# Two attention phases with a work order per slot, and two routed-expert phases with 63 tiles and four spare row sets

## The chip, the cores and the metric

The kernel runs on one core of one Trainium2 chip. The metric is the device time of one execution in microseconds (us). The kernel before took 5871.18 us as the median of three runs (5855.35 to 5877.53). The profile comes from a further execution of the same program, which took 5851.84 us; its profiled span, from the first to the last instruction, is 5850.0 us.

## The reference

The program is a macaron of two transformer layers over `x` of 2 x 2048 tokens with 256 channels, everything in float32:

```
x = x + 0.5 * L0_ffn(layernorm(x))      # 64 experts, top 8 of grouped scores, capacity 256, shared expert
x = x + L0_attn(layernorm(x))           # 16 heads of 16, ALiBi slopes, causal
x = x + 0.5 * L0_ffn(layernorm(x))
x = x + 0.5 * L1_ffn(layernorm(x))      # 32 experts, top 1, shared expert
x = x + L1_attn(layernorm(x))           # differential attention: two softmax maps per head, causal
x = x + 0.5 * L1_ffn(layernorm(x))
```

Both attentions compute exact softmax weights:

```
L0:  y = softmax(q k^T / 4 + slope * (key - query), causal) v
L1:  y = (softmax(q1 k1^T / 4) - lambda_head * softmax(q2 k2^T / 4)) v   # both causal
     then each head's 32 outputs are normalised and multiplied by Wc
L1_ffn routed part: tokens sorted by expert; per expert silu(x Wg) * (x Wu) Wd
```

## The kernel before, in words

The phases run one after the other; the names that the profile shows begin with a letter for the phase: `a` and `c` are the two L0 feed-forward blocks, `b` the L0 attention, `d` and `f` the two L1 feed-forward blocks, `e` the L1 attention. Within them `n` is the normalisation, `r` the routing with the shared expert, `e` the routed experts, `p` the projections, `a` the attention core, `o` the output product. The change touches `ba` and `ea` (attention cores) and `de` and `fe` (routed experts of L1), and in passing `dn`, `fn`, `dr`, `fr`.

**Attention core** (`attention_phase`). The work is cut into steps of four head maps: 8 steps in `ba` (4 heads each), 16 in `ea` (2 heads with two maps each). A step has 40 units: a unit is a block of 512 queries against a tile of 128 keys (`UNITS`; the four query blocks have 4, 8, 12 and 16 key tiles). The last four units of a query block are diagonal (units 0 to 3, 8 to 11, 20 to 23, 36 to 39). A unit has four slots, one per head map, so a step has 160 slots. All five engines walk the same written list, `step_order`, with these entries:

- `B`: the scores of one slot, keys by queries, on TensorE (line 1617) into one of four PSUM banks `psB`; ScalarE takes the exponential into the ring `pr` of four units (line 1715). The subtraction of the row maximum is part of this product: three rows of the query operand `qx` hold the negative maximum in three bf16 levels.
- `V`: the product of a unit's four weight tiles with the values (line 1634, float32, four column groups of 32), two units behind the scores.
- `A`: one of 144 items that compute row maxima in advance: a score product queries by keys on TensorE (line 1594), for a diagonal tile a second small product that adds the mask (line 1597), and a reduction on VectorE (line 1733). They go through a ring `psA` of three PSUM banks. 78 of the items belong to the step that comes next and so need that step's operands.
- `L` and `M`: the maxima of a group of query tiles are split in three levels on VectorE, transposed on TensorE (line 1603), copied, and stored into `qx` by four DMAs that GpSimd issues (line 1551). The scores of query blocks 0, 2 and 3 wait for their group (`s_m`).
- `K`: VectorE inverts the previous step's row sums. `C` (only `ea`): one float32 product per query block (line 1641) that subtracts the second map from the first, copied by VectorE (line 1769) and stored by SyncE.

The causal mask of the scores is applied in `ba` by a second product on TensorE for each diagonal slot (line 1620) and in `ea` by GpSimd, which zeroes the upper triangle of a diagonal unit's weights after the exponential (line 1563).

SyncE's queue in a step carries, in this order: the previous step's sums out and back as columns (`sums_out`); the queries and values of the next step (`load`, 14 plus 1 DMAs); the inverse sums out and back, spread over partitions (`inverses_in`, 1 plus 4 DMAs); the results. GpSimd issues the 14 key loads of the next step after unit 1 (`ba`) or 3 (`ea`), and multiplies the previous step's outputs by the inverse sums (`scaled`, line 1556) after unit 14, for which it waits until the inverse sums have landed. The first `A` item of the next step, in slot 76, waits for all of that step's query and key loads:

```
                            if d and not arrived:
                                arrived = True
                                pe.wait_ge(s_lq[1 - s], 16 * nld * (use + 1))
                                pe.wait_ge(s_lk[1 - s], 16 * nld * (use + 1) + 16 * lk0[1 - s])
```

The query loads of a step are made of DMAs that read 16 rows with 3, 2 or 1 copies (`load_queries`, the copies as a leading dimension of the source).

**Routed experts of L1** (`experts1_phase`). Tokens are grouped by expert in tiles of 128; the number of tiles is fixed at 64, and unused rows of a tile point at 128 spare rows behind the real ones. Per tile SyncE loads three weight matrices (512 KB each, ring of 4), GpSimd gathers the rows six tiles ahead and, when ScalarE has copied a result, scatters it to `routed`. Before a scatter GpSimd waits until the one before has landed, since two tiles may both write the spare rows:

```
                    if n or run:

                        pool.wait_ge(s_o[(n - 1) % NY1], o0 + 16 * ((n - 1) // NY1 + 1))
```

Of the kernel before, what the change touches and what calls it, by code (L numbers as in the profile page):

```python
# [34 lines left out]
NS1 = T // P + E1  # L35
# [26 lines left out]
def rings_of(eng, count, body, ring=RING, start=0):  # L62

    i0, i1 = start // ring, count // ring
# [6 lines left out]
    for u in range(ring):  # L73
        body(count - ring + u, u, i1, None, ring - u)
# [76 lines left out]
def norm_phase(nc, name, x, stats, xnT, ident, rows=None, width=0, gate=None, E=0, logits=None, loads=(), s_w=None):  # L151
# [3 lines left out]
    with Scope(nc, name) as sc:  # L155
# [20 lines left out]
        with nc.Block() as block:  # L176

            @block.sync
            def _(sp):
# [4 lines left out]
                if rows is not None:  # L184
                    sp.wait_ge(s_zero, 1)
                    sp.dma_start(rows[DUMMY:DUMMY + P, :], zero[:, 0:width]).then_inc(s_zrow, 16)
# [9 lines left out]
                    sp.wait_ge(s_zrow, 16)  # L196
# [294 lines left out]
def slot_table(nc, dve, c, R, t1, t2, idx, NCOL):  # L491
# [7 lines left out]
    c.link(nc.vector.scalar_tensor_tensor(t1, t1, R["dummy"][:, 0:1], t2, ALU.subtract, ALU.mult))  # L499
    c.link(nc.vector.tensor_scalar(idx, t1, R["dummy"][:, 0:1], None, ALU.add))  # L500
# [308 lines left out]
def route1_phase(nc, name, D, C, x, xnT, logits, rows, eid, idx, dest, wg, wu, wd, s_w):  # L809
# [3 lines left out]
    with Scope(nc, name) as sc:  # L813
# [14 lines left out]
                 iota=C["iota_h"], code=C["code"], dummy=C["dummy"], pf=sc.sb("pf", [P, NT]),  # L828
# [82 lines left out]
def experts1_phase(nc, name, D, C, x, stats, rows, routed, eid, idx, ident, s_g, s_o, run):  # L911
# [3 lines left out]
    g0, o0 = run * 16 * (NS1 // RING), run * 16 * (NS1 // NY1)  # L915
    FC = F1 // P
    with Scope(nc, name) as sc:
# [23 lines left out]
        with nc.Block() as block:  # L941

            @block.sync
            def _(sp):
# [9 lines left out]
                for u in range(NY1):  # L954
                    sp.wait_ge(s_o[u], o0 + 16 * (NS1 // NY1))
# [6 lines left out]
            def _(pool):  # L962
                bound = pool.to_reg(T + P - 1)
# [11 lines left out]
                for n in range(NS1):  # L975
# [14 lines left out]
            def _(pe):  # L990
# [34 lines left out]
                down(NS1 - 1, RING - 1, None)  # L1025

            @block.scalar
            def _(act):
# [5 lines left out]
                def copy_result(n, u, k, first):  # L1034
                    act.wait_ge(s_y, n + 1)
                    if first is None or first >= 4:
                        act.wait_ge(s_o[u % 4], o0 + 16 * (quarter(k, u) - 1))
# [13 lines left out]
                copy_result(NS1 - 1, RING - 1, NS1 // RING, None)  # L1051

            @block.vector
            def _(dve):
                def scale(n, u, k, first):
                    dve.wait_ge(s_g[u], g0 + 16 * k)
# [239 lines left out]
M_LATER, K_AT, C_AT = 6, 10, 23  # L1296
RING_KINDS, NRING = ("A", "M", "C"), 3
NEXP = 4
LOAD_AT, SCALE_AT = (1, 3), 14


def step_order(two_maps, with_prev, with_next):
# [4 lines left out]
    at = {}  # L1307
    put = lambda slot, *e: at.setdefault(slot, []).append(e)

    def spread(d, items, slots):  # L1310
        total, weights = sum(COST[i] for i in items), sum(_WEIGHT[s] for s in slots)
        where, done, passed = 0, 0, _WEIGHT[slots[0]]
        for i in items:
            while done * weights > passed * total and where < len(slots) - 1:
                where += 1
                passed += _WEIGHT[slots[where]]
            put(slots[where], "A", (d, i))
            done += COST[i]
            if i in KIND_LAST:
                k = KIND_LAST.index(i)  # L1320
                put(slots[where], "L", (d, k))
                put(slots[where] + M_LATER, "M", (d, k))

    spread(0, range(CUT, NA), range(NEXT_AT))
    if with_next:
        spread(1, range(CUT), range(NEXT_AT, NSLOT))
    if with_prev:
        put(HV * K_AT, "K", 0)
        if two_maps:
            for Q in range(QB):  # L1330
                put(HV * (C_AT + 2 * Q), "C", Q)
    order = []
    for n in range(NSLOT):
        j, hh = n // HV, n % HV
        order.append(("B", (j, hh)))
        if hh == 2 and (j >= 2 or with_prev):
            order.append(("V", j - 2))
        order += at.get(n, [])
# [46 lines left out]
def attention_phase(nc, name, D, C, OP, vd, yT, sums, sgn, maps, MR, s_m, st0, s_lk, lk0, s_first, run):  # L1385
# [9 lines left out]
    with Scope(nc, name) as sc:  # L1395
# [28 lines left out]
        NK = len(KINDS)  # L1424

# [31 lines left out]
        def released(order, slots, earlier, earlier_slots, st):  # L1457
# [3 lines left out]
            for d, o, banks in ((-1, earlier, earlier_slots), (0, order, slots)):  # L1461
                n = -sum(k == "A" for k, _ in o) if d else 0
                for k, a in o:
# [10 lines left out]
                    else:  # L1474
                        last[bank] = (s_yn, (at - 1) * QB + a + 1)
            return out

# [4 lines left out]
        with nc.Block() as block:  # L1482

            @block.sync
            def _(sp):
# [25 lines left out]
                def result_out(st, s, Q):  # L1511
                    if two:
                        sp.wait_ge(s_yn, st * QB + Q + 1)
                        sp.dma_start(yT[ds(st * YR, YR), Q * BLK:(Q + 1) * BLK], yo[0:YR, Q % 2, :]).then_inc(s_yo[Q % 2], 16)
# [6 lines left out]
                def body(st, s, use, prev, nxt, before):  # L1521
                    if prev:
                        sums_out(st - 1, 1 - s, use + s - 1)
                    if nxt:
# [3 lines left out]
                    if prev:  # L1528
                        inverses_in(st - 1, 1 - s, use + s - 1)
# [16 lines left out]
            def _(pool):  # L1546
# [19 lines left out]
                def body(st, s, use, prev, nxt, before):  # L1566
                    for k, a in step_order(two, prev, nxt):
# [21 lines left out]
            def _(pe):  # L1589
# [16 lines left out]
                def scores(j, hh, st, s, first):  # L1606
# [5 lines left out]
                    if n >= NEXP or not first:  # L1612
# [3 lines left out]
                    slot = exp_slot(n)  # L1616
                    last = nc.tensor.matmul(psB[:, slot, off:BLK], kx[0:KB, s, hh, kt * P:(kt + 1) * P],  # L1617
                                            qx[0:KB, s, hh, Q * BLK + off:(Q + 1) * BLK], start=True, stop=two or r < 0)
                    if r >= 0 and not two:
# [4 lines left out]
                def values(j, st, s):  # L1624
# [3 lines left out]
                    if two and j in DIAGONAL:  # L1628
# [63 lines left out]
                if two:  # L1692
                    for Q in range(QB):
                        pe.wait_ge(s_ar, steps * NA)
                        pe.wait_ge(s_mT, steps * NK)
                        pe.wait_ge(s_yn, (steps - 1) * QB + max(Q - NRING + 1, 0))
# [539 lines left out]
```

## Time and profile before

| stretch of the profiled execution (us) | length | PE busy | DVE busy | ACT busy | POOL busy | PEclk |
|---|---|---|---|---|---|---|
| profiled execution as a whole, 5851.84 (span 5850.0) | 5850.0 | 4976.3 | 3405.7 | 2567.2 | 1846.9 | 0.915 |
| `ba`, 831.60 to 1762.70 | 931.10 | 885.21 | 715.15 | 615.10 | 144.68 | 0.96 |
| `de`, 2693.50 to 3086.30 | 392.80 | 360.65 | 64.16 | 81.20 | 132.29 | 0.96 |
| `ea`, 3306.10 to 5119.10 | 1813.00 | 1753.83 | 1482.53 | 1223.25 | 459.80 | 0.98 |
| `fe`, 5435.90 to 5824.60 | 388.70 | 359.21 | 65.08 | 81.20 | 132.47 | 0.97 |

The busy time of PE (TensorE's matmuls) overlaps itself, since a matmul's end is drawn after the next has begun; what a matmul costs the engine is read from the distance between two starts. PEclk is the share of the full clock that was granted. A window of the trace gives the same sums for any stretch, and a row of the timeline gives start, length, engine, line, operation, and in brackets how long the engine had been idle and what ended that.

### The profile page before, as it was taken

The page shows a single profiled execution, that of the slowest core. Times are in us where ns is not written, and L with a number is a line of the kernel's source. Part 1 is how long each engine was busy: PE and PEld are TensorE (multiplying, and loading weights), DVE is VectorE, ACT ScalarE, POOL GpSimd, SP SyncE. Part 2 cuts the span into 40 slices and gives each one's busy share as a digit, 9 for nine tenths or more (in the row PEclk, how much of TensorE's full clock was granted, in tenths as well). Part 3 has the DMA queues.
Part 4 walks back from the last instruction along what each step waited for, and adds up shares of the span by engine and source line. Part 5 has one row for each costly group of instructions (what it writes and reads, how often), then busy time and mean ns, then how long its engine had stood idle before and what let it go on. Part 6 is the DMA issues. An engine that isn't in the chain of part 4 may idle for free. (4 is left out here: it accounts for less than half of the span.)

```text
span 5850.0 us, 82564 instructions
## 1 busy us (share of the span) xinstructions
PE 4976.3 (85%) x28956; PEld 2669.9 (46%) x28960; DVE 3405.7 (58%) x6353; ACT 2567.2 (44%) x5102; POOL 1846.9 (32%) x1808
## 2 busy tenths in 40 slices
PE   6566389999997566499996999999999999879897
PEld 3455233333334455357992333333333333245896
DVE  7512478887756721241118788888888888553111
ACT  2311127666672311132224176776776776622221
POOL 2388511112101288533331022222222222104332
PEclk9777789999998688699998899999999999989998
DMA  3477571223303277615985521122122122130798
GB/s 106 113 150 149 118 201 31 58 45 64 68 18 104 75 158 149 143 41 192 319 291 175 142 46 42 41 65 49 40 67 46 41 67 46 23 104 1 270 328 264
DMA packets 501495, 650.54 MB, mean 111 GB/s; under 512 B 147710, under 2 KB 358846, under 8 KB 496478
## 3 DMA queue, kind: packets, MB, share of 16 engines
q1 hardware_dynamic: 368126, 492.26, 27.4%
q0 software_dynamic: 133056, 154.15, 13.3%
q8 instruction: 191, 3.13, 0.2%
q14 instruction: 122, 1.00, 0.1%
HBM read 484.79 MB, written 160.01 MB: 110 GB/s over the span
## 5 line engine op out<-in xcount | busy, mean ns | idle before, releaser
L1733 DVE TENSOR_REDUCE ea_mx<-ea_psA 128x1 f32<-128x512 f32 (+3 forms) x2304 | 1373.4, 653 | 239.8 <-PE ea_psA L1594 145.0
L1715 ACT ACTIVATE ea_pr<-ea_psB 128x512 f32<-128x512 f32 (+3 forms) x2560 | 1198.6, 535 | 563.4 <-PE ea_psB L1617 553.6
L1594 PE MATMUL ea_psA<-ex_kx,ex_qx 99*128 99x512 bf16 (+3 forms) x2560 | 867.6, 357 | 18.3 <-DVE ea_mx L1733 12.6
L1617 PE MATMUL ea_psB<-ex_qx,ex_kx 99*128 99x512 bf16 (+3 forms) x2560 | 845.4, 349 | 0.0
L1733 DVE TENSOR_REDUCE ba_mx<-ba_psA 128x1 f32<-128x512 f32 (+3 forms) x1152 | 686.4, 653 | 153.2 <-PE ba_psA L1594 103.5
L1715 ACT ACTIVATE ba_pr<-ba_psB 128x512 f32<-128x512 f32 (+3 forms) x1280 | 602.1, 536 | 297.8 <-PE ba_psB L1620 154.9
L1634 PE MATMUL ea_psO<-ea_pr,ea_vx 128*32 128x512 f32 (+3 forms) x5120 | 602.1, 542 | 22.3 <-POOL ea_pr L1563 15.8
L1594 PEld LDWEIGHTS ea_psA<-ex_kx,ex_qx 99*128 99x128 bf16 x2560 | 249.7, 98 | 549.7 <-DVE ea_mx L1733 426.1
L1594 PE MATMUL ba_psA<-bx_kx,bx_qx 108*128 108x512 bf16 (+3 forms) x1280 | 444.7, 365 | 7.3 <-PEq L1148 3.7
L1617 PE MATMUL ba_psB<-bx_qx,bx_kx 108*128 108x512 bf16 (+3 forms) x1280 | 427.1, 351 | 19.5 <-DMA bx_qx<-ba_mT 19.1
L1617 PEld LDWEIGHTS ea_psB<-ex_qx,ex_kx 99*128 99x128 bf16 x2560 | 246.2, 98 | 307.9 <-ACT ea_pr L1715 140.9
L1563 POOL TENSOR_SCALAR_AFFINE_SELECT ea_pr<-ea_pr 128x512 f32<-128x512 f32 x256 | 162.5, 637 | 629.0 <-ACT ea_pr L1715 628.8
L1634 PE MATMUL ba_psO<-ba_pr,ba_vx 128*32 128x512 f32 (+3 forms) x2560 | 301.4, 543 | 2.1 <-ACT ba_osb L1705 2.1
L1551 POOL DMA_DIRECT2D ex_qx<-ea_mT x192 | 106.6, 563 | 483.5 <-DVE ea_mT L1755 482.7
L1594 PEld LDWEIGHTS ba_psA<-bx_kx,bx_qx 108*128 108x128 bf16 x1280 | 126.1, 99 | 282.0 <-DVE ba_mx L1733 209.2
L716 POOL DMA_INDIRECT acc<-ce_y,c_idx x128 | 204.7, 1599 | 43.8 <-issue 36.0
L716 POOL DMA_INDIRECT acc<-ae_y,a_idx x128 | 204.4, 1597 | 43.7 <-issue 35.7
L1634 PEld LDWEIGHTS ea_psO<-ea_pr,ea_vx 128*32 128x32 f32 x5120 | 102.0, 108 | 243.8 <-ACT ea_pr L1715 181.2
L1597 PE MATMUL ea_psA<-all_cb 128*128 128x128 bf16 x1024 | 205.0, 224 | 0.0
L793 DVE TENSOR_TENSOR ae_h<-ae_sg,ae_psH 128x256 f32<-128x256 f32 x64 | 26.9, 421 | 300.5 <-ACT ae_sg L774 300.5
L793 DVE TENSOR_TENSOR ce_h<-ce_sg,ce_psH 128x256 f32<-128x256 f32 x64 | 26.9, 421 | 298.6 <-ACT ce_sg L774 298.6
L1617 PEld LDWEIGHTS ba_psB<-bx_qx,bx_kx 108*128 108x128 bf16 x1280 | 124.3, 99 | 145.0 <-ACT ba_pr L1715 59.8
(529 smaller groups left out, 8169.0 us busy)
## 6 DMA issues: line engine op xcount, KB each, us to landing
de_wg<-in_L_rg SPq DMA_DIRECT2D x64, 512.0 KB, 4.6
de_wu<-in_L_ru SPq DMA_DIRECT2D x64, 512.0 KB, 5.8
de_wd<-in_L_rd SPq DMA_DIRECT2D x64, 512.0 KB, 7.4
fe_wg<-in_L_rg SPq DMA_DIRECT2D x64, 512.0 KB, 4.6
fe_wu<-in_L_ru SPq DMA_DIRECT2D x64, 512.0 KB, 5.7
fe_wd<-in_L_rd SPq DMA_DIRECT2D x64, 512.0 KB, 7.3
ae_w<-in_L_w SPq DMA_DIRECT2D x64, 384.0 KB, 3.8
ce_w<-in_L_w SPq DMA_DIRECT2D x64, 384.0 KB, 3.8
```

The lines of the kernel that those rows point to most:

```text
L716: nc.gpsimd.indirect_dma_start(out=acc[a], out_offset=column(n, a), in_=y[:, n % RING, a, :], in_offset=None, bounds_check=bound, oob_is_e ...
L793: nc.vector.tensor_tensor(h[:, u % 2, :], sg[:, u % 2, :], psH[:, u % 2, 1, :], ALU.mult).then_inc(s_hh, 1)
L1551: pool.dma_start(qx[MR:MR + 3, s, hh, t0 * P:(t0 + tc) * P].rearrange("l (t q) -> l t q", q=P), mT[hh * 3 * tc:(hh + 1) * 3 * tc, k, :]).t ...
L1563: nc.gpsimd.affine_select(own, own, [[0, HV], [1, P]], ALU.is_ge, 0.0, base=0, channel_multiplier=-1).then_inc(s_pm, 1)
L1594: last = nc.tensor.matmul(psA[:, slot, at:at + n], qx[0:KB, s, hh, t * P:(t + 1) * P], kx[0:KB, s, hh, k:k + n], start=True, stop=not diag)
L1597: last = nc.tensor.matmul(psA[:, slot, at + n - P:at + n], C["identb"], C["maskA"], start=False, stop=True)
L1617: last = nc.tensor.matmul(psB[:, slot, off:BLK], kx[0:KB, s, hh, kt * P:(kt + 1) * P], qx[0:KB, s, hh, Q * BLK + off:(Q + 1) * BLK], start ...
L1634: last = nc.tensor.matmul(psO[hh * VW:(hh + 1) * VW, off:BLK], vx[:, s, kt, vcol:vcol + VW], pr[:, j % 4, hh, off:BLK], start=(kt == 0), s ...
L1715: nc.scalar.activation(pr[:, j % 4, hh, off:BLK], psB[:, exp_slot(n), off:BLK], ACT.Exp).then_inc(s_exp, 1)
L1733: v.tensor_reduce(out, src, AX.X, ALU.max).then_inc(s_ar, 1)
```

## The change

1. L1 experts: 63 tiles, which is the most that 4096 tokens in 32 groups can fill; the ring helper takes counts that are no multiple of 8. The unused rows of tile n point at spare set n mod 4 (four sets of 128 rows), and the wait of a scatter for the one before is removed. The normalisation zeroes four spare sets with four DMAs where there was one.
2. `ba` masks the weights of all diagonal units on GpSimd, as `ea` did; the mask product on TensorE stays only for the head with the steepest slope (16 slots in each of two steps).
3. `ea` subtracts the maps in two pairs per step: two products write the two halves of one PSUM bank, one VectorE copy takes both.
4. The order: the number of `A` items after each slot and the slots of the `V` products are written out per phase; `M` comes 7 slots after `L` (6 before); `K` after unit 5 (10 before); `C` after slots 90 and 117 (92, 100, 108 and 116 before).
5. SyncE sends the inverse sums ahead of the next step's loads. GpSimd issues the key loads after unit 3 in both phases and scales after unit 12.

```
-NS1 = T // P + E1
+NS1 = (T - E1) // P + E1
+SPARE1 = 4
...
                 if rows is not None:
                     sp.wait_ge(s_zero, 1)
-                    sp.dma_start(rows[DUMMY:DUMMY + P, :], zero[:, 0:width]).then_inc(s_zrow, 16)
+                    for at in range(DUMMY, rows.shape[0], P):
+                        sp.dma_start(rows[at:at + P, :], zero[:, 0:width]).then_inc(s_zrow, 16)
...
                     pool.wait_ge(s_yc, n + 1)
-                    if n or run:
-
-                        pool.wait_ge(s_o[(n - 1) % NY1], o0 + 16 * ((n - 1) // NY1 + 1))
                     nc.gpsimd.indirect_dma_start(
...
-M_LATER, K_AT, C_AT = 6, 10, 23
+K_AT = 5
...
-LOAD_AT, SCALE_AT = (1, 3), 14
+LOAD_AT, SCALE_AT = 3, 12
+MAXIMA_AFTER = (
+          ("21110101201001002210020011212013001302100000300200130110111121111100210301100021"
+          "21110211020200102020211111301120022101020010031111111111201211012210110003200100"),
+          ("21110100012010021110022001232011101201210010100111120110111211003021110030101112"
+          "02011103021001030010211102202112002121001020321021021020111031100210020101130000"))
+VALUES_AFTER = ((2, 6, 9, 12, 17, 21, 27, 31, 35, 36, 40, 45, 51, 52, 59, 61, 65, 70, 72, 77,
...
+M_LATER = (7, 7)
+MERGE_AFTER = (90, 117)
...
+        def steep(st, hh):
+            return not two and SLOPES[(st * HV + hh) % NHEAD] * P > 80
...
                     if prev:
                         sums_out(st - 1, 1 - s, use + s - 1)
+                        inverses_in(st - 1, 1 - s, use + s - 1)
                     if nxt:
                         if prev:
                             sp.wait_ge(s_av, st * NU)
                         load(st + 1, 1 - s)
-                    if prev:
-                        inverses_in(st - 1, 1 - s, use + s - 1)
...
-                        if two and j in DIAGONAL:
+                        if j in DIAGONAL:
                             masked(j, st)
-                        if j == LOAD_AT[two] and nxt:
+                        if j == LOAD_AT and nxt:
...
-                    if r >= 0 and not two:
+                    if masking:
                         last = nc.tensor.matmul(psB[:, slot, off:off + P], C["identb"], C["maskB"],
                                                 start=False, stop=True)
...
-                def difference(Q, st, s, slot):
+                def difference(pair, st, s, slot):
                     pe.wait_ge(s_z, st)
-                    nc.tensor.matmul(psA[0:YR, slot, 0:BLK], C["merge"], rec[:, 1 - s, Q * BLK:(Q + 1) * BLK],
-                                     start=True, stop=True).then_inc(s_af, 1)
+                    for r in range(2):
+                        Q = 2 * pair + r
+                        last = nc.tensor.matmul(psA[r * YR:(r + 1) * YR, slot, 0:BLK], C["merge"],
+                                                rec[:, 1 - s, Q * BLK:(Q + 1) * BLK], start=True, stop=True)
+                    last.then_inc(s_af, 1)
```

## Rows read from the trace of the kernel before

**Rows 1.** Windows: A:B length, busy PE, PEld, DVE, ACT, POOL, PEclk, DMA share, GB/s.

```profile
984.60:1654.10 669.50, 647.03 (x4628) 251.10 (x4626) 537.67 (x979) 462.51 (x984) 114.47 (x162) 0.98 0.28 58
3457.10:5001.40 1544.30, 1510.66 (x10012) 535.17 (x10013) 1298.38 (x2353) 1071.14 (x2296) 409.18 (x602) 1.00 0.22 51
...
4342.80:4451.30 108.50, 107.45 (x721) 38.17 (x718) 92.46 (x169) 76.55 (x164) 29.27 (x43) 1.00 0.22 52
...
2706.00:3071.70 365.70, 355.52 (x2667) 335.55 (x2666) 62.85 (x125) 79.78 (x189) 122.08 (x118) 0.99 0.92 310
```

**Rows 2.** Chain of work that ended last, in `fe`: start, length, what.

```profile
5452.68 2.05 PE fe_psG L1017 x16
...
5585.44 1.79 PE fe_psG L1017 x16
...
5590.96 1.79 PE fe_psG L1017 x16
...
5813.17 2.42 DMA routed<-fe_y,f_idx
...
5816.35 2.44 DMA routed<-fe_y,f_idx
```

**Rows 3.** Waits in `de`: who waited for whom, total us, times, longest.

```profile
POOL routed L985 <- DMA routed<-de_y,d_idx: 197.1, 57, 5.4
```

**Rows 4.** Timeline of PE in `ba`: start, length, line, idle before.

```profile
1044.24 0.22 PE L1620 MATMUL ba_psB<-all_cb 128*128 128x128 bf16 x1
1044.30 0.38 PE L1594 MATMUL ba_psA<-bx_kx,bx_qx 108*128 108x512 bf16 x1
```

**Rows 5.** Costliest groups: busy, mean ns, idle before, what ended it.

```profile
L1634 PE MATMUL ea_psO<-ea_pr,ea_vx 128*32 128x512 f32 (+3 forms) x5120 | 602.1, 542 | 22.3 <-POOL ea_pr L1563 15.8 <-ACT ea_osb L1705 6.5
```

**Rows 6.** Waits in `ba`.

```profile
PEld ba_psB L1617 <- DMA bx_qx<-ba_mT: 21.5, 9, 7.2
```

**Rows 7.** Timeline of POOL in `ba`, step from 1314.5: the maxima store.

```profile
1329.24 2.25 POOL L1551 DMA_DIRECT2D bx_qx<-ba_mT  x4
```

**Rows 8.** Timeline of PE in `ea`, step from 4342.8.

```profile
4354.78 0.38 PE L1617 MATMUL ea_psB<-ex_qx,ex_kx 99*128 99x512 bf16 x1
...
4390.79 0.22 PE L1594 MATMUL ea_psA<-ex_kx,ex_qx 99*128 99x128 bf16 x1
...
4408.10 1.07 PE L1641 MATMUL ea_psA<-ea_rec,all_cf 128*64 128x512 f32 x2
4409.10 0.39 PE L1617 MATMUL ea_psB<-ex_qx,ex_kx 99*128 99x512 bf16 x1
```

**Rows 9.** Timeline of DVE, then of POOL, in the same step of `ea`.

```profile
4369.23 0.54 DVE L1760 RECIPROCAL ea_sm<-ea_sm 128x64 f32<-128x64 f32 x1
...
4354.07 3.48 POOL L1381 DMA_DIRECT2D ex_kx<-lv  x6
...
4392.48 4.53 POOL L1556 TENSOR_TENSOR ea_rec<-ea_osb,ea_rec 128x2048 f32<-128x2048 f32 x1 [19.58 <-DMA ea_rec<-sums]
```

**Rows 10.** Timeline of SP in the same step of `ea`.

```profile
4351.34 4.60 SPq L1369 DMA_DIRECT2D ex_qx<-lv  x6
...
4370.09 0.35 SPq L1503 DMA_DIRECT2D sums<-ea_sm  x1
```

**Rows 11.** DMA issues: KB each, median us from issue to landing.

```profile
ea_rec<-sums SPq DMA_DIRECT2D x64, 256.0 KB, 4.6
...
ea_sm<-sums SPq DMA_DIRECT2D x16, 32.0 KB, 1.8
sums<-ea_sm SPq DMA_DIRECT2D x16, 32.0 KB, 16.9
...
ba_sm<-sums SPq DMA_DIRECT2D x8, 32.0 KB, 9.0
```

**Rows 12.** Start of `ea`: SP's first query load, then a window.

```profile
3306.47 4.11 SPq L1369 DMA_DIRECT2D ex_qx<-lv  x6
...
3322.00:3330.00 8.00, 5.70 (x19) 1.34 (x18) 7.58 (x17) 0.00 (x0) 0.00 (x0) 0.50 0.13 51
```

More of the change, by code:

```diff
@@ L911, in experts1_phase @@
 def experts1_phase(nc, name, D, C, x, stats, rows, routed, eid, idx, ident, s_g, s_o, run):
-    g0, o0 = run * 16 * (NS1 // RING), run * 16 * (NS1 // NY1)
+    uses = lambda ring, u: (NS1 - u + ring - 1) // ring
+    g0, o0 = ([run * 16 * uses(ring, u) for u in range(ring)] for ring in (RING, NY1))
     FC = F1 // P
@@ L1295 @@
 CUT = next(i for i in range(NA) if sum(COST[:i]) >= (1 - _OWN) * sum(COST))
-M_LATER, K_AT, C_AT = 6, 10, 23
+K_AT = 5
 RING_KINDS, NRING = ("A", "M", "C"), 3
 NEXP = 4
-LOAD_AT, SCALE_AT = (1, 3), 14
-def step_order(two_maps, with_prev, with_next):
[L1307 to L1332, printed above, removed]
+LOAD_AT, SCALE_AT = 3, 12
[5 more added lines that the diff above has]
+VALUES_AFTER = ((2, 6, 9, 12, 17, 21, 27, 31, 35, 36, 40, 45, 51, 52, 59, 61, 65, 70, 72, 77,
[3 rows of a table added]
+M_LATER = (7, 7)
+MERGE_AFTER = (90, 117)
+def step_order(two_maps, with_prev, with_next):
+    counts, where, later = MAXIMA_AFTER[two_maps], VALUES_AFTER[two_maps], M_LATER[two_maps]
+    items = [(0, i) for i in range(CUT, NA)] + [(1, i) for i in range(CUT)]
+    at, order = {}, []
     for n in range(NSLOT):
@@ L1335, in step_order @@
         order.append(("B", (j, hh)))
-        if hh == 2 and (j >= 2 or with_prev):
-            order.append(("V", j - 2))
-        order += at.get(n, [])
+        if n in where and (where.index(n) >= 2 or with_prev):
+            order.append(("V", where.index(n) - 2))
+        order += at.pop(n, [])
+        for _ in range(int(counts[n])):
+            d, i = items.pop(0)
+            if d and not with_next:
+                continue
+            order.append(("A", (d, i)))
+            if i in KIND_LAST:
+                k = KIND_LAST.index(i)
+                order.append(("L", (d, k)))
+                at.setdefault(min(n + later, NSLOT - 1), []).append(("M", (d, k)))
+        if with_prev and n == HV * K_AT:
+            order.append(("K", 0))
+        if with_prev and two_maps and n in MERGE_AFTER:
+            order.append(("C", MERGE_AFTER.index(n)))
     return order
@@ L1692, in _ @@
                 if two:
-                    for Q in range(QB):
+                    for pair in range(NPAIR):
                         pe.wait_ge(s_ar, steps * NA)
                         pe.wait_ge(s_mT, steps * NK)
-                        pe.wait_ge(s_yn, (steps - 1) * QB + max(Q - NRING + 1, 0))
-                        difference(Q, steps, steps % 2, (Q + NRL + NR) % NRING)
+                        pe.wait_ge(s_yn, (steps - 1) * NPAIR)
+                        difference(pair, steps, steps % 2, (pair + NRL + NR) % NRING)
             @block.scalar
@@ L1808, in _ @@
                     last = NR0 + NR1 + (steps - 2) * NR + NRL
-                    for Q in range(QB):
-                        difference(Q, steps, (Q + NRL + NR) % NRING, last + Q + 1)
+                    for pair in range(NPAIR):
+                        difference(pair, steps, (pair + NRL + NR) % NRING, last + pair + 1)
 def output_phase(nc, name, D, C, x, stats, yT, wo, scale, norm):
```

60 lines of the change are left out of this document (34 added, 26 removed), and 3 rows, old and new, of the table VALUES_AFTER.

## The prediction

> **What bounds the kernel now.** I read the windows by stage first. In the attention cores PE is busy nearly all of the time: six steps of `ba` take 669.5 us, 111.6 each, and 14 steps of `ea` 1544.3, 110.3 each, with PE idle for 3.7 and 2.4 us of a step; VectorE stands at 90 and 93 us of it, ScalarE at 77, GpSimd at 19 and 29 [rows 1]. One quiet step of `ea` takes 108.5 [rows 1]. So a TensorE instruction that goes shortens a step by its start-to-start cost, as long as VectorE's 93 us and the DMAs keep up. In `fe` the chain of waits is TensorE at one tile per 5.52 us (5585.44 to 5590.96) as long as nothing is late [rows 2]; what makes it late is GpSimd, which stands 197 us in `de` in waits for the scatter before and then gathers late [rows 3]. In `de` PE idles 10.2 of 365.7 us [rows 1].
>
> The sums below are made against the profiled 5851.84 us (a span of 5850.0 and 1.8 around it); the median of the runs, 5871.18, is 19.3 above, and I carry the difference over to it.
>
> **Routed experts: -37 us.** One tile less is 5.5 us in each phase, 11 in all, and that part is sure, since TensorE works through unused tiles like any other. The wait for the scatter before goes. In `fe` the second tile starts at 5452.68 and the last product ends where the result's copy starts, 0.47 us ahead of the scatter at 5813.17, so 360.0 us for 63 tiles, where 63 times 5.52 and a last product of 2 us are 350 [rows 2]: 10 us lost, and 10.2 in `de`. At the end two scatters follow each other, 2.4 us each, where one would be left: 3 us per phase [rows 2]. 11 + 20 + 6 = 37. Behind the removed wait stood the gathers; ScalarE still waits for the scatter four tiles back, over 20 us earlier, against 5 us of landing. What is late next is TensorE itself. The rate of DMA traffic doesn't rise above what it is where PE runs without gaps, so I see no new bound; ends: -11 (scatters still follow one another) and -40. The three further zeroing DMAs on SyncE and one more VectorE operation in the routing lie beside a shared expert that is bound by TensorE: nothing, at most 2 us.
>
> **`ba`, mask products: -28 us.** A mask product costs 0.06 us from its start to the next (1044.24 to 1044.30) [rows 4], not the 0.22 of its bar. 16 diagonal units x 4 slots x 8 steps are 512; 2 steps x 16 slots stay; 480 x 0.058 = 28. The work goes to GpSimd, 128 operations which in `ea` cost GpSimd 10 us a step beside 80 us of idle time, and lie between the exponential and a product two units (5 us) later. Where that cover is gone, `ea` shows the price: TensorE waited 15.8 us in 16 steps for masks [rows 5], 8 us for eight steps. I take nothing; ends 0 and +8.
>
> **`ba`, late maxima: -22 us.** The scores of query blocks 2 and 3 wait 21.5 us, up to 7.2 at once, for the maxima that GpSimd stores into `qx` [rows 6]. In the step from 1314.5 these stores were issued at 1329.24 straight behind 14 key loads [rows 7], and the second group stands behind `scaled`. With the key loads after unit 3 the first group is issued ahead of them, as in `ea`, where this wait doesn't occur; with `scaled` after unit 12 the second is free too. Ends 0 and -30, the latter with the slow clock that followed such gaps.
>
> **`ea`, pairs: -32 us.** One difference costs 1.00 us (4408.10 to 4409.10): two float32 passes [rows 8]. Two of them on separate halves of the columns should run side by side, as the four heads of `V` do on quarters. So each of 32 pairs (two in each of 16 steps) saves 1.0. Ends: -5 if they follow one another (only the changeover is saved) and -32. VectorE's 32 copies fewer lie beside TensorE: nothing.
>
> **`ea`, small waits: -22 us.** `V` waits 15.8 us for masks and 6.5 for the eviction of the result bank [rows 5]; the first comes where GpSimd has stood in `scaled` until 4392.48 and beyond [rows 9] and is late for unit 20. Ends 0 and -30.
>
> **Orders by hand: +10 us.** A new list has its own short waits; 0.45 us in each of 22 steps. Ends -10 and +40, from the 1.8 us that lie between the mean and the quiet step of `ea` [rows 1].
>
> **Loads behind the inverse sums: +40 us.** This is the step that can turn the sign. The 78 items of the next step start in slot 76, 48.0 us into the step (4390.79 against 4342.8) [rows 8], and need all queries and keys. Now the query loads are issued from 4351.34, 8.5 us in, and a 32 KB write queued behind them at 4370.09 lands only 16.9 us later, at 44.2 us [rows 10, 11]: they drain 35.7 us after the first issue, 4 us ahead of the need. In the changed queue two round trips come first. `K` follows slot 20 (4354.78, 12.0 us in) [rows 8]; VectorE's inversion ran at 4369.23, and the write left 0.9 us after it [rows 9, 10], so with VectorE 1 us behind TensorE the write is issued at 14 us. It lands after 1.8 us on a free queue or 9.0 beside key loads [rows 11], which run then (issued from 4354.07, 11.3 us in) [rows 9]; I take 5. Four broadcasts take 1.5 us to issue, so loads start at 20.5. Alone they last about 26: at the start of `ea` they are issued from 3306.47, and at 3322 to 3330 the DMA share is still 0.13, which is two of 16 engines [rows 12]; the tail ends near 3332.5. With 4.6 us of broadcasts ahead in the same queue [rows 11], less some overlap: 20.5 + 26 + 3.5 = 50 against 48, so 2 us late in each of 14 steps of `ea` and 6 of `ba` (same loads; need at slot 78 and 32 mask products sooner): +40. Ends: 14 + 1.8 + 1.5 + 26 = 43.3, in time, 0; and 14 + 9 + 1.5 + 35.7 = 60.2, 12 late, +240. I take the middle, as the nearest rows are those of the loads alone: the key loads have then mostly passed.
>
> The Trainium skill says why moving these loads hurts (DMA: Bandwidth & Descriptors, Rules for kernel authors): a leading zero-stride broadcast of c copies confines a DMA to at most c of the 16 engines. The share of 0.13 agrees with two engines for the loads of 2 and 3 copies. By that rule no other traffic's absence shortens them below the 26 us seen alone, and the third rival below stands.
>
> Sum: -37 - 28 - 22 - 32 - 22 + 10 + 40 = -91. 5851.8 - 91 = 5761 for a profiled execution, 5871 - 91 = 5780 for the median.
>
> **Rivals.**
>
> 1. The loads are in time (the write of the inverse sums lands in under 3 us): -131, 5740. For it: 1.8 us in `ea` today. Against: 9.0 us in `ba` beside key loads.
> 2. The halves of a bank don't run side by side: +27, 5807. For it: no 64-column products run so here. Against: `V` does it with 32 columns.
> 3. Loads far too late, the slower side: at slot 76 of each step TensorE stands for the queries. Each further us costs 20; the gain of 91 is used up at 6.5 us late and the run is 0.5% slower from 8. At 9.5 us, with 1 us per step lost to the half clock behind such a gap: +7.5 x 20 + 20 = +170 over the forecast, 5950. For it: 35.7 us of drain today, and SyncE issuing only after two landings. Against: today's drain shares the engines with key loads, which would be through.
> 4. A middle of that, 6 us late: +80, 5860, no change that can be told.
> 5. The change doesn't do what it says in the experts: scatters still land one after another: +26, 5806. Against: the queue takes gathers and loads beside them already.
>
> **How the numbers follow.** Forecast 0.45, rival 1 0.25, rival 2 0.08, rival 3 0.07, rival 4 0.08, rival 5 0.07. A measurement of this kernel tells 0.5%, 29 us, from no change. Faster: 0.45 + 0.25 + 0.08 + 0.07 = 0.85; same: 0.08; slower: 0.07. Range: from 5715, a little beyond rival 1 with the small waits at their better ends, to 5860, rival 4. Forecast's own range, with pairs and orders at their ends, is 5740 to 5820.
>
> **What would show it.** Per step: `ba` near 106 and `ea` near 108 us. PE's wait before the first maxima product of slot 76 (78 in `ba`), ended by a DMA into `qx`: near 2 us forecast, none rival 1, over 6 rival 3. The wait of the scores for `bx_qx<-ba_mT` gone. L1641's products in pairs about 1.1 us apart from start to next (2.0 in rival 2). L1620 with 32 instances. In `de` and `fe` 62 intervals of 5.52 and scatters that overlap. Wrong it would be if `ea`'s steps stay at 110 or more with PE idle at slot 76, or if VectorE, then at 91 of 106 us, is what PE waits for.

## The result and the profile after

The kernel with the change took 5908.35 us as the median of five runs (5904.69 to 5910.13), against 5871.18 before: a ratio of 1.0075, with a 95% interval of 1.0058 to 1.0091 (the two medians alone give 1.0063). It is slower by less than one per cent where I had forecast 1.6% faster, and it lies outside my range of 5715 to 5860 us.

By phase, from the two traces (first to last instruction):

| phase | before | after | difference |
|---|---|---|---|
| `ba` | 931.1 | 946.9 | +15.8 |
| `ea` | 1813.0 | 1882.6 | +69.6 |
| `de` | 392.8 | 367.5 | -25.3 |
| `fe` | 388.7 | 367.4 | -21.3 |
| `dn` and `fn`, each | 34.0, 34.2 | 39.9, 40.0 | +5.9 |
| all else and gaps | | | +7.8 |
| span | 5850.0 | 5908.3 | +58.3 |

The experts gained; the attentions lost. The windows of the kernel after, first six steps of `ba`, 14 steps of `ea`, then `de` without its ends, answer to [rows 1] (columns as there):

```profile
986.30:1674.30 688.00, 626.38 (x4260) 233.18 (x4260) 539.44 (x979) 456.97 (x984) 175.53 (x258) 0.96 0.28 56
3458.20:5076.00 1617.80, 1499.11 (x10014) 539.08 (x10012) 1284.32 (x2325) 1062.79 (x2296) 410.22 (x602) 0.96 0.22 49
2731.50:3076.00 344.50, 344.50 (x2620) 328.87 (x2619) 59.22 (x123) 77.63 (x185) 120.66 (x117) 1.00 0.97 324
```

PE does less in both attentions (626 for 647 us in `ba`, 1499 for 1511 in `ea`), yet a step takes 114.7 and 115.6 us instead of 111.6 and 110.3: PE now idles for 10.3 and 8.5 us of each step, and its clock is at 0.96. In `de` it has no idle time left. Where PE idles, the waits of PE alone say, in the six steps of `ba` and then in the 14 of `ea` (total us, times, longest):

```profile
PE ba_psA L1608 <- issue: 59.4, 6, 11.9
PE ba_psO L1649 <- ACT ba_osb L1723: 1.6, 6, 0.3
...
PE ea_psA L1608 <- issue: 101.8, 14, 9.5
PE ea_psA L1608 <- DVE ea_mx L1751: 9.7, 21, 0.6
```

One wait per step, 9.9 us in `ba` and 7.3 in `ea`. "issue" says only that the profile names no releaser; line 1608 is a maxima product, and the timeline of PE in one step of `ea` (from 4382.3) shows which:

```profile
4429.26 0.59 PE L1632 MATMUL ea_psB<-ex_qx,ex_kx 99*128 99x512 bf16 x2
4434.99 0.26 PE L1608 MATMUL ea_psA<-ex_kx,ex_qx 99*128 99x128 bf16 x1 [5.13 <-issue]
4435.05 0.31 PE L1611 MATMUL ea_psA<-all_cb 128*128 128x128 bf16 x1
4435.15 0.31 PE L1608 MATMUL ea_psA<-ex_kx,ex_qx 99*128 99x128 bf16 x1
```

It is the first item of the next step, in slot 76 (78 in `ba`), at which the code waits for the next step's queries and keys. The trace's records of landings say which of the two it was: in each of the 20 steps the last query load lands 0.09 us before TensorE goes on, and the last key load 16 to 23 us before. The products behind it have their starts 0.10 us apart where the same forms are 0.05 to 0.06 apart at full clock: behind the gap TensorE runs at its lower level of 1.2 GHz. SyncE's queue in that step, the first load issued 19.7 us into it:

```profile
4394.72 0.32 SPq L1517 DMA_DIRECT2D sums<-ea_sm  x1
4399.71 1.95 SPq L1522 DMA_DIRECT2D ea_rec<-sums  x4
4401.97 4.60 SPq L1377 DMA_DIRECT2D ex_qx<-lv  x6
4406.63 0.29 SPq L1380 DMA_DIRECT2D ex_qx<-in_c_q  x1
4407.01 13.79 SPq L1377 DMA_DIRECT2D ex_qx<-lv  x6
```

Four windows of that step: while the loads share the engines with key loads and broadcasts (DMA share 0.87), when these have landed (0.26, four busy engines of 16), while TensorE stands at slot 76 (0.13, two busy engines), and behind the gap (granted clock 0.55):

```profile
4402.30:4416.30 14.00, 14.00 (x103) 5.48 (x104) 12.47 (x21) 10.64 (x27) 4.07 (x5) 1.00 0.87 151
4416.30:4422.30 6.00, 6.00 (x39) 1.87 (x40) 4.61 (x9) 4.93 (x11) 3.00 (x1) 1.00 0.26 94
4430.30:4434.30 4.00, 0.00 (x0) 0.00 (x0) 0.84 (x5) 0.46 (x1) 0.00 (x0) 0.80 0.13 52
4435.00:4440.00 5.00, 5.00 (x28) 2.20 (x29) 1.35 (x3) 1.39 (x3) 0.00 (x0) 0.55 0.01 4
```

And the DMA issues, where the landing of a broadcast answers to the 4.6 us of [rows 11]:

```profile
ea_rec<-sums SPq DMA_DIRECT2D x64, 256.0 KB, 10.4
```

Four other steps of the change show in the trace as the prediction had them. Routed experts, in the chain of `fe`: neighbouring tiles are 5.52 us apart, and one scatter is left at the end.

```profile
5850.33 1.79 PE fe_psG L1020 x16
...
5855.85 1.79 PE fe_psG L1020 x16
...
5874.38 2.42 DMA routed<-fe_y,f_idx
```

The timeline of PE in `ea`: a pair of differences takes 1.01 us to the next start, which answers to [rows 8].

```profile
4466.45 1.08 PE L1658 MATMUL ea_psA<-ea_rec,all_cf 128*64 128x512 f32 x4 [0.20 <-DVE ea_mx L1751]
4467.46 0.61 PE L1632 MATMUL ea_psB<-ex_qx,ex_kx 99*128 99x512 bf16 x2
```

The mask product of `ba` by its line (durations in ns, first and last start): 32 are left.

```profile
L1635 PE MATMUL ba_psB<-all_cb x32: 219/221/314, 881.9 to 1442.6; 128*128 128x128 bf16 x32
```

The costliest groups: V's idle time fell from 22.3 us [rows 5] to 3.0.

```profile
L1649 PE MATMUL ea_psO<-ea_pr,ea_vx 128*32 128x512 f32 (+3 forms) x5120 | 612.1, 550 | 3.0 <-POOL ea_pr L1577 0.8
```

### The profile page after: what moved, and what is told of

It reads as the page before. It is cut to its first block and busy times, and to the rows that moved or that the text cites. A ratio compares the mean times of both kernels' runs of the same rounds, so it can differ in the third digit from the quotient of the medians.

```text
span 5908.3 us, 81400 instructions
## 1 busy us (share of the span) xinstructions
PE 4925.5 (83%) x28396; PEld 2644.7 (45%) x28396; DVE 3388.4 (57%) x6319; ACT 2547.3 (43%) x5096; POOL 1925.1 (33%) x1932
## 5 line engine op out<-in xcount | busy, mean ns | idle before, releaser
L1608 PE MATMUL ea_psA<-ex_kx,ex_qx 99*128 99x512 bf16 (+3 forms) x2560 | 788.5, 359 | 117.7 <-issue 101.8
L1632 PE MATMUL ea_psB<-ex_qx,ex_kx 99*128 99x512 bf16 (+3 forms) x2560 | 775.3, 352 | 1.0 <-ACT ea_pr L1733 0.4
L1608 PE MATMUL ba_psA<-bx_kx,bx_qx 108*128 108x512 bf16 (+3 forms) x1280 | 402.8, 367 | 64.7 <-issue 59.4
L1632 PE MATMUL ba_psB<-bx_qx,bx_kx 108*128 108x512 bf16 (+3 forms) x1280 | 388.1, 352 | 1.2 <-ACT ba_pr L1733 0.6
L721 POOL DMA_INDIRECT acc<-ce_y,c_idx x128 | 204.7, 1599 | 44.3 <-issue 35.7
L1611 PE MATMUL ea_psA<-all_cb 128*128 128x128 bf16 x1024 | 217.7, 232 | 0.0
L1070 DVE TENSOR_TENSOR de_h<-de_sg,de_psU 128x512 f32<-128x512 f32 x63 | 43.3, 687 | 287.1 <-PE de_psU L1020 287.1
L1070 DVE TENSOR_TENSOR fe_h<-fe_sg,fe_psU 128x512 f32<-128x512 f32 x63 | 43.4, 688 | 286.9 <-PE fe_psU L1020 286.9
```

The source lines that it names most:

```text
L721: nc.gpsimd.indirect_dma_start(out=acc[a], out_offset=column(n, a), in_=y[:, n % RING, a, :], in_offset=None, bounds_check=bound, oob_is_e ...
L1070: nc.vector.tensor_tensor(h[:, u % 2], sg[:, u % 2], psU[:, u % 2], ALU.mult).then_inc(s_hh, 1)
L1608: last = nc.tensor.matmul(psA[:, slot, at:at + n], qx[0:KB, s, hh, t * P:(t + 1) * P], kx[0:KB, s, hh, k:k + n], start=True, stop=not diag)
L1611: last = nc.tensor.matmul(psA[:, slot, at + n - P:at + n], C["identb"], C["maskA"], start=False, stop=True)
```

## The experiments

The theory to be tested: the loads start late, behind the inverse sums, and then drain slowly, because their copies hold them on two of the 16 DMA engines; TensorE pays at slot 76 (78 in `ba`). Its rivals: the engines are simply full then; or the hand-written order is what is slow. The kernel before ran beside each group of experiments, at medians of 5858 to 5869 us; ratios are against it, and differences to the changed kernel are against its 5908.35 us.

**e1_spread: the loads' rows as the outer loop.** The same 14 DMAs carry the same bytes.

```
             for n in (3, 2, 1):
-                for h, hh in enumerate(range(HV)[own]):
-                    signal(eng.dma_start(op.qx[at:at + n * DH, s, hh, :],
-                        lq[3 - n, ds(r0 + h * DH, DH), :].unsqueeze(0).broadcast_to((n, DH, S))))
-                at += n * DH
+                for c in range(n):
+                    signal(eng.dma_start(op.qx[at:at + DH, s, own, :],
+                        lq[3 - n, ds(r0, 2 * DH), :].rearrange("(h r) s -> r h s", r=DH)))
+                    at += DH
```

> The changed kernel with one edit: the 14 query loads of a step carry the same rows, but each copies 16 rows of two heads with the rows as the outer loop, where before one head's rows stood under 3, 2 or 1 copies as the outer loop. Theory A (the loads start late behind the inverse sums, and drain slowly because the copies hold them on two of the 16 DMA engines): they drain well ahead of slot 76, the waits of 7.3 us at that slot (101.8 in ea, 59.4 in ba) and the half clock behind them go, steps fall to about 105 (ba) and 106.5 (ea), the run to 5690 to 5730. Rival B (the engines are full of key loads and broadcasts then, and the number of engines a load may use does not matter): the loads still land after 50 us of the step, and at most a third of the wait goes: 5850 or more. Rival C (the hand-written order is what is slow): waits appear elsewhere, steps stay over 112.

Measured: 5698.86 us, ratio 0.9727 (0.9694 to 0.9760), 209 less than the changed kernel. Windows of six steps of `ba` and of 14 of `ea`, then two of the step from 4229.5: while its loads share the engines with key loads and broadcasts, and when these have landed:

```profile
980.10:1601.90 621.80, 615.35 (x4260) 227.83 (x4261) 538.36 (x979) 457.05 (x984) 175.82 (x258) 1.00 0.35 62
3382.70:4864.60 1481.90, 1465.07 (x10013) 529.47 (x10012) 1280.86 (x2325) 1059.87 (x2296) 411.01 (x602) 1.00 0.29 53
4255.50:4265.50 10.00, 10.00 (x77) 3.69 (x70) 8.37 (x15) 8.19 (x21) 3.19 (x4) 1.00 1.02 191
4265.50:4272.50 7.00, 7.00 (x43) 1.87 (x40) 6.19 (x10) 5.03 (x10) 3.13 (x1) 1.00 0.66 143
```

What PE waits for most in those steps of `ba`:

```profile
PE ba_psA L1608 <- DMA bx_kx<-in_c_k: 3.8, 2, 3.1
```

Compare the DMA shares of like stretches: beside the other traffic 1.02 for 0.87, and once the query loads are left to themselves 0.66, up to their last landing at 42.9 us of the step, for 0.26 falling to 0.13. In `ea` the last one lands at 40 to 45 us of the step, not at 53 to 57, the wait of 101.8 us is gone, and a step takes 105.9; in `ba` 103.6, with a small wait for the last key load left. Theory A holds; both rivals fall. The rule of the Trainium skill that the prediction named (DMA: Bandwidth & Descriptors, Rules for kernel authors: a leading zero-stride broadcast of c copies holds a DMA to at most c engines) is borne out by this pair of runs.

**e2_order_back: the old order on SyncE alone.** `inverses_in` stands behind `load` again.

> The changed kernel with the old order on SyncE: queries and values of the next step first, the inverse sums behind them; everything else as changed. Theory A: the loads drain at 41 to 45 us of the step as in the kernel before, the wait at slot 76 goes, about 200 us; but the inverse sums land at 46 to 52 us, so GpSimd stands in the scaling after unit 12 until then, and the masks of units 20 and 21 come about 3 us late: some 60 us come back, 5760 to 5800. Rival C (the hand-written order and places are what is slow): 5880 or more.

Measured: 5820.69 us, ratio 0.9931 (0.9902 to 0.9960): 88 less than the changed kernel, so the place of the loads is what cost it the gain, but 20 to 60 more than expected. PE's waits over the run:

```profile
PE ea_psO L1650 <- POOL ea_pr L1578: 30.3, 13, 4.6
PE ba_psO L1650 <- POOL ba_pr L1578: 28.0, 8, 5.5
PE ba_psA L1609 <- DMA bx_kx<-in_c_k: 23.5, 6, 6.3
```

The first two are the masks behind GpSimd's waiting scaling, 58 us as expected. The third I had not counted: in `ba` the key loads, moved from unit 1 to unit 3, now run beside the query loads and in the six steps land at 49.6 to 54.8 us, after slot 78 at 48.3 to 48.7.

**e3_before_swap: the suspected part alone, in the kernel before.** Inverse sums ahead of the loads, and `K_AT` 5 instead of 10.

> The kernel before with two edits: SyncE sends the inverse sums ahead of the next step's loads, and VectorE inverts the sums after unit 5 instead of 10. Theory A: the loads are issued from about 20 us of the step instead of 8.5, land 6 to 9 us after slot 76 in 14 steps of ea and 6 of ba, with half clock behind each: +160, less some 30 from masks and maxima that no longer stand behind a waiting scaling: 5970 to 6030. Rival B (only the moved key loads or the new order make the loads late): 5840 to 5870.

Measured: 5979.97 us, ratio 1.0202 (1.0165 to 1.0239), as theory A has it. PE's waits:

```profile
PE ea_psA L1593 <- issue: 96.6, 14, 8.8
PE ba_psA L1593 <- DVE ba_mx L1732: 44.3, 23, 9.2
```

In `ea` it is the wait of the changed kernel (101.8) nearly to the number, without any of the new order. In `ba` the loss has another place, slot 24, where PE stands for VectorE. VectorE's own waits say what for: with the inversion brought forward to slot 20 it stands for the sums, which run beside the key loads of unit 1 (43.7 of it at the end of the phase).

```profile
DVE ba_sm L1759 <- DMA ba_sm<-sums: 82.9, 7, 43.7
```

**e4_before_spread: the rewritten loads alone, in the kernel before.**

> The kernel before with the query loads alone rewritten (rows as the outer loop). The loads are in time there today, so TensorE gains nothing at slot 76. Theory A: they drain near 25 us instead of 42, so the inverse sums behind them land near 32 instead of 46 to 52, GpSimd no longer stands in the scaling, and the waits of V for masks (15.8 us) and of the ba scores for maxima (part of 21.5) shrink: 5825 to 5865. Rival B (the number of engines does not matter): no change, 5871.

Measured: 5857.18 us, ratio 0.9996 (0.9976 to 1.0015), no change, which by itself speaks for neither of the two expectations. The windows (six steps of `ba`, 14 of `ea`):

```profile
988.40:1693.40 705.00, 651.41 (x4629) 252.22 (x4629) 537.43 (x979) 463.24 (x984) 114.67 (x162) 0.96 0.32 55
3484.20:5003.40 1519.20, 1504.14 (x10016) 533.80 (x10013) 1295.20 (x2353) 1070.75 (x2296) 410.68 (x602) 1.00 0.29 52
```

And a wait of PE:

```profile
PE ba_psB L1617 <- DMA bx_qx<-ba_mT: 51.1, 6, 9.8
```

Two changes cancel. In `ea` 14 steps fall from 1544.3 [rows 1] to 1519.2, since the masks are in time. In `ba` six steps rise from 669.5 to 705.0: the maxima's stores, which GpSimd issues behind the key loads, now come 8.5 us late per step; TensorE waits 51.1 us for them in the six steps, 19.1 in the same steps of the kernel before.

**e5_before_keys3: as e4, and the key loads of `ba` after unit 3.** `LOAD_AT` is (3, 3) for (1, 3).

> The kernel before with the rewritten query loads (as in e4_before_spread) and with GpSimd's key loads of ba after unit 3 instead of unit 1; nothing else. In e4 the scores at unit 12 of ba waited 7 to 10 us in six steps for the maxima, whose stores GpSimd issues behind the key loads. Theory: with the stores issued ahead of the key loads this wait goes, with the half clock behind it: ba falls from 965.6 to about 880 to 900, the run to 5770 to 5795. Rival (the stores are late because of the traffic of the loads, wherever they stand in the queue): ba stays over 940, 5835 or more.

Measured: 5828.56 us, ratio 0.9954 (0.9933 to 0.9974). The wait for `bx_qx<-ba_mT` is gone and `ba` falls from 965.6 to 917.4. It misses the expected 880 to 900: in three of eight steps PE stands 3.8 to 3.9 us in slot 78 for a reduction of VectorE. VectorE is late there because one small operation that splits the maxima takes 4.4 to 4.5 us instead of 0.17, and in all three steps it ends with GpSimd's scaling, which has just begun. The timelines of VectorE and GpSimd, first in one of these steps, then in one where the operation comes ahead of the scaling:

```profile
1256.73 4.53 DVE L1744 TENSOR_SCALAR ba_ml<-ba_m 128x16 bf16<-128x16 f32 x1
1256.73 4.51 POOL L1556 TENSOR_TENSOR ba_rec<-ba_osb,ba_rec 128x2048 f32<-128x2048 f32 x1 [31.23 <-DMA ba_rec<-sums]
...
1369.29 0.17 DVE L1744 TENSOR_SCALAR ba_ml<-ba_m 128x16 bf16<-128x16 f32 x1
1369.98 4.53 POOL L1556 TENSOR_TENSOR ba_rec<-ba_osb,ba_rec 128x2048 f32<-128x2048 f32 x1 [29.72 <-DMA ba_rec<-sums]
```

e1 has no such meeting. That the scaling holds the operation is read from these times; no run tests it by itself.

**e6_spread_zero and e9_spread_zero_last: the zeroing of the spare rows.** Both start from e1. e6 issues the zeroing DMAs from ScalarE; e9 issues them on SyncE behind the row stores:

```
-                    sp.wait_ge(s_zero, 1)
-                    for at in range(DUMMY, rows.shape[0], P):
-                        sp.dma_start(rows[at:at + P, :], zero[:, 0:width]).then_inc(s_zrow, 16)
                     with sp.Fori(0, NB // 2) as i:
...
+                    sp.wait_ge(s_zero, 1)
+                    for at in range(DUMMY, rows.shape[0], P):
+                        sp.dma_start(rows[at:at + P, :], zero[:, 0:width]).then_inc(s_zrow, 16)
                     for u in range(2):
                         sp.wait_ge(s_rows[u], 16 * (NB // 2))
```

> The kernel e1_spread with one more edit: the four zeroing DMAs of a normalisation are issued from ScalarE's queue instead of SyncE's, where they stand ahead of the row stores. Theory (the three further zeroing DMAs cost 5.9 us in dn and 5.9 in fn because the row stores queue behind them): dn and fn fall from 38.7 and 39.7 to 34 or less, the run to 5680 to 5690. Rival (the rows' traffic itself is what the stores wait for): no change, 5699.

> The kernel e1_spread with the zeroing DMAs of the normalisations issued behind all row stores on SyncE. e6 showed that another queue does not help: VectorE still waited 8 us for the first row store to land. Theory (the three further zeroing DMAs hold the DMA engines ahead of the first row stores): dn and fn fall from 38.7 and 39.7 to 32 to 35, the run to 5685 to 5693. Rival (they cost the same wherever they land): dn and fn stay at 38 to 40, 5699.

Measured: e6 5699.96 us, ratio 0.9730 (0.9711 to 0.9749), nothing gained over e1; e9 5686.28, ratio 0.9702 (0.9683 to 0.9722), 12.6 less than e1, with `dn` and `fn` at 33.8 and 33.3, 11.3 less in the two. VectorE's wait for the first row store to land, in `dn` of the kernel after, of e6 and of e9:

```profile
DVE dn_xn L225 <- DMA rows<-dn_xn: 7.9, 1, 7.9
```

```profile
DVE dn_xn L222 <- DMA rows<-dn_xn: 7.3, 1, 7.3
```

```profile
DVE dn_xn L225 <- DMA rows<-dn_xn: 4.7, 2, 4.3
```

The queue is not what holds the store; the zeroing traffic ahead of it is, from whichever queue it comes.

**e7_spread_old_order: e1 with the order of before.** `step_order` and `M_LATER` of the kernel before, but with the two paired products of `ea`, behind units 23 and 27, and with the inversion still after unit 5.

> The kernel e1_spread with the order of the kernel before: the maxima items spread by the formula, a V after each third slot of a unit, M six slots after L, the two differences after units 23 and 27; K stays after unit 5 and all else as in e1_spread. By the prediction the hand-written order costs 10 us, so the old one would give 5685 to 5695. By the steps of e1_spread (105.9 in ea, where the quiet step of before less the pairs gives 106.5, and 102.4 in ba) the old order is slower by 0.6 to 1.5 us a step: 5710 to 5735.

Measured: 5719.47 us, ratio 0.9764 (0.9746 to 0.9782): the old order is 20.6 us slower than the hand-written one. Against e1, six steps of `ba` take 6 us more and 14 of `ea` 17:

```profile
980.20:1607.90 627.70, 619.89 (x4263) 225.17 (x4260) 535.62 (x979) 456.10 (x984) 176.28 (x258) 1.00 0.35 62
3388.80:4887.50 1498.70, 1476.86 (x10012) 528.34 (x10012) 1273.96 (x2325) 1068.91 (x2296) 411.12 (x602) 1.00 0.30 53
```

**e8_spread_pe_masks: e1 with the masks of `ba` back on TensorE.**

> The kernel e1_spread with the causal mask of ba back on TensorE: a second product on each diagonal slot, no masking on GpSimd in ba, no wait of V for it. The term of the prediction: 480 products by 0.058 us, so 28 us slower, ba at 907, 5727. Rival (V waits for GpSimd's masks and gives part of it back): 5 to 20 us slower. Rival (the mask product is hidden): no change.

Measured: 5717.51 us, ratio 0.9760 (0.9742 to 0.9778), 18.6 slower than e1. A step without waits takes 106.1 us against 102.4: 3.7 us for 64 products, which over the 480 of all eight steps is 28, as the term had it. Over six steps it is 637.9 against 621.8, 16 where 21 was to be expected (two of the eight steps differ by 48 products only): the shorter steps of e1 reach slot 78 sooner and there wait for key loads (4.2 us in the trace, and a lower clock behind it). All of `ba` takes 899.5 us against 879.4, a difference of 20.

```profile
980.90:1618.80 637.90, 636.02 (x4628) 250.75 (x4627) 538.57 (x979) 461.71 (x984) 115.13 (x162) 1.00 0.34 61
```

**e10_spread_back: e1 with the old order on SyncE.**

> The kernel e1_spread with the old order on SyncE: queries and values first, then the inverse sums. With loads that use all engines they are issued from 8 us and drain near 27, the inverse sums land near 36 to 40 in ea, and GpSimd's scaling after unit 12 (about 31 us) waits until then, which no mask needs before unit 20 (51 us). Theory A (once the loads are spread their place hardly matters): within 15 us of e1_spread, 5690 to 5715. Rival (early inverse sums are worth something by themselves): 5730 or more, by V waiting for masks as in e2.

Measured: 5709.10 us, ratio 0.9746 (0.9726 to 0.9767), 10 more than e1. With loads on all engines it hardly matters which goes first, where with loads on two engines it was 88 us the other way.

**e11_after_keys1: the changed kernel, key loads of `ea` after unit 1.** This asks why the last of the loads landed 34 us after the first was issued.

> The changed kernel with GpSimd's key loads of ea issued after unit 1 (about 5 us into the step) instead of unit 3 (11 us); ba as changed. Theory A, on why the query loads drain 34 us after their first issue and not 26 to 30: the broadcasts of the inverse sums and the first query loads share the engines with the key loads. With these 6 us earlier the broadcasts land in less than their 10.4 us, the last query lands near 50 to 52 us of the step instead of 55, and the wait at slot 76 falls from 7.3 to 3 to 5 us; about 14 x 3 x 1.3 = 55 us less in ea, 5840 to 5870. The maxima's stores then stand behind the key loads on GpSimd as in ba before, so some waits for them may appear at unit 12 and are told apart in the trace. Rival (what counts is the late issue and the two engines alone): last query at 54 to 56 as before, wait at 7, 5900 or more.

Measured: 5888.30 us, ratio 1.0037 (1.0025 to 1.0049), 20 less than the changed kernel; the time missed. The broadcasts' landing, in the DMA issues:

```profile
ea_rec<-sums SPq DMA_DIRECT2D x64, 256.0 KB, 4.5
```

The timeline of GpSimd in one step:

```profile
3919.30 3.48 POOL L1389 DMA_DIRECT2D ex_kx<-lv  x6
...
3923.25 3.51 POOL L1389 DMA_DIRECT2D ex_kx<-lv  x6
...
3927.18 0.76 POOL L1577 TENSOR_SCALAR_AFFINE_SELECT ea_pr<-ea_pr 128x512 f32<-128x512 f32 x1
```

And what V waits for over the run:

```profile
PE ea_psO L1649 <- POOL ea_pr L1577: 90.4, 16, 7.6
```

The broadcasts land in 4.5 us instead of 10.4, and the last query lands 28 us after the first issue instead of 34: so far the mechanism holds. But a new wait of 5.6 us per step stands at slot 16: GpSimd issues key loads for 8 us (3919.30 to 3927.18) with the mask of unit 2 behind them. The inversion comes behind that wait, so the loads are first issued at 24 to 28 us of the step instead of 20 to 21, and the last one lands at 52 to 55 where 50 to 52 was expected and 53 to 57 was measured before. The wait at slot 76 is gone mostly because TensorE itself now reaches that slot at 54 to 57 us instead of 47, and not because the loads come much earlier.

**e12_before_experts: the experts' part alone, in the kernel before.**

> The kernel before with the part of the change that concerns the routed experts alone: 63 tiles, four spare sets, no wait for the scatter before, four zeroing DMAs in the normalisations; both attentions as before. Prediction: 37 us less. By the phases of the traces: 25 and 21 us less in the routed experts, 6 more in each of the two normalisations, so 35 less, 5820 to 5830 (ratio 0.994). Rival (the gain in the phases is only shifted to what follows): 5850 or more.

Measured: 5832.15 us against 5868.63, ratio 0.9937 (0.9919 to 0.9955): 36.5 us less.

The fastest version found is e9: 2.98% faster than the kernel before and 3.7% than the changed one (0.9702 / 1.0075).

## Why the prediction was wrong

| term | forecast | measured | by |
|---|---|---|---|
| experts | -37 | -36.5 | e12 |
| `ba` mask products | -28 | -19 (-20 in the phase) | e8 |
| `ba` late maxima | -22 | wait of 21.5 gone | waits after, e5 |
| `ea` pairs | -32 | about -32: two products in 1.01 us, one took 1.00 | timeline after |
| `ea` small waits of V | -22 | -19 of idle time | groups after |
| orders by hand | +10 | -21 | e7 |
| loads behind the inverse sums | +40 | +209 | e1 |

**The step that failed is the last term**, the loads behind the inverse sums: put at +40 us, measured at +209. Rival 3, to which I gave 0.07, came true in its mechanism. That its price fits as well (+170 over the forecast, against 209 - 40 = 169) is in part luck: it had the loads 9.5 us late and 1 us per step for the lower clock behind the gap, and measured were 8.1 us of wait on average over the 20 steps and 2.25 us more of busy TensorE per step than in e1. Of the parts of the term:

- The start was right: first load forecast at 20.5 us, issued at 19.7 to 21.3 in `ea`; the write of the inverse sums took 5.0 us of the 5 assumed.
- The drain was mis-sized: 29.5 us forecast, about 34 measured. I let the broadcasts land in 4.6 us and took the key loads for "mostly passed". In `ea` they land until 33 to 40 us of the step; the broadcasts then took 10.4 us, and the queries queue behind them. e11 shows it: with the key loads out of the way 4.5 and 28 us. The prediction had a row for the drain beside key loads, 35.7 us, and used it only for the far end of the range. By its landings the drain of the kernel before had lasted 32 to 36 us in `ea`, 34 on average, as it does after; the change moved its start and not its length. I took the row of the loads alone as the nearest because I had not traced when the key loads would land in the new queue.
- `ba` was priced like `ea`. There the first load is issued at 21 to 23 us, the drain ends at 57 to 60, and the wait is 9.9 us against 7.3.
- A microsecond of waiting was priced at one. With the 161.2 us of waits (101.8 + 59.4) e1 takes 202 us from the two attention cores, about 1.3 for each, through the lower clock behind the gaps (0.55 in the window above). Only rival 3 counted that.

In the other direction, hand orders that gain 21 instead of costing 10 (measured with the rewritten loads, e7) hid part of the error. In the experts the sum is right and its parts are not: the phases gained 47 us, more than the 37, and the three zeroing DMAs, costed at nothing to 2 us since a shared expert would cover them, cost 11.8. They lie in the normalisation, ahead of the row stores that VectorE waits for, and not beside the shared expert. The mask products cost what was computed, but 8 to 9 us of their gain were given back, part of it to a wait that the shorter step itself brought on. The measured terms add to +60, beside 58 between the spans of the two traces and 37 between the two medians; late maxima, pairs and small waits are read from traces and were not tried one by one.

Of the signs named: `de` and `fe` run at 5.52 us a tile without a gap, the pairs take 1.0, the maxima's wait is gone, the mask products are 32; `ea` steps of 110 or more with PE idle at slot 76 was the sign of a wrong forecast, and came. The releaser that I said would be named, a DMA into `qx`, was not: the profile calls it "issue". The place in the code, the landings of the query loads and e1 identify it.

## What to carry to other kernels

A load moved behind something in its queue has to be timed to its last landing, not its first issue, with all transfers that then share its engines; where the profile has a row for the drain in company and one for the drain alone, the one in company is the term and the other the bound. Before loads are moved, look at how many engines they use: here a DMA share of 0.13 [rows 12] said it before the change, and rewriting one loop order was worth 209 us in the changed kernel, and nothing in the one before, where the loads were in time. And a shorter step moves every deadline in it forward, so each cover (loads, masks, stores behind an engine that issues DMAs) is checked again against the new step.

## What was not expected of the hardware

- Spreading a load over all engines can slow what it meets: in e4 TensorE waited 51 us for the maxima's stores in six steps of `ba` where it had waited 19, with the same bytes moved.
- Where zeroing DMAs are issued from did not matter (7.9 and 7.3 us of wait from two queues); issuing them after the stores did (11.3 us over the two phases).
- DMAs that GpSimd issues cost it 0.6 us each: 14 of them are 8 us in which it masks nothing, and in e11 TensorE paid 5.6 us a step for that.
- A small VectorE operation of 0.17 us took as long as GpSimd's scaling beside it, 4.4 to 4.5 us, in the three steps of e5 where it met the scaling's start; so did one in the kernel before (4.39 us at 3506.44) and one in e10 (4.51 us at 1443.35).
